# Three attention layers on eight cores: transposed scores seven steps behind the scores, maxima transposed first, their two copies issued from two queues

## The chip, the cores and the metric

The kernel runs on all 8 cores of one Trainium2 chip. Each core takes one of the 8 sequences (512 tokens by 256 features) and runs the same program; the cores do not talk to each other. The metric is the device time of one execution in microseconds (us), that of the slowest core.

## The reference, cut to what matters

A block of two cross attentions and one self attention (16 heads of 16 features each), with a mixture of eight SwiGLU experts behind the self attention and a mixture of eight low-rank experts at the end:

```
x = x + tanh(g_xattn[0]) * attention(layernorm(x), ctx, mask)          # layer 0 of the kernel
h = xf + attention(rmsnorm(xf));  h = h + moe(rmsnorm(h))               # layer 1 and the expert stage; xf = layernorm(x)
x = x + tanh(g_ffn[0]) * h
x = x + tanh(g_xattn[1]) * attention(layernorm(x), ctx)                # layer 2
x = x + tanh(g_ffn[1]) * lora_moe(layernorm(x))
# attention: softmax(q k^T / sqrt(16)) v per head, then the output projection
```

## The kernel before, in words

Each attention layer is one loop of 46 steps (`STEPS`). The heads are taken in 8 pairs (`PAIRS`), and each pair has four steps, one for each 128 queries or keys, so there are 32 scoring steps. The five engines run this loop as five instruction streams in program order, tied by semaphores; the table of step numbers at the head of the file says what stands in which step.

In step i, TensorE does the following.

- `score` (L866; `score_alone`, L850, in the first two pairs): the scores of queries by keys, one matmul for each of the two heads. VectorE takes the row maximum of each (`neg_max`, L1400).
- The task "N" (L733), in steps 5, 9, 13, ..., 33 (`N_AT`): when the four steps of a pair are scored, GpSimd splits the 16 columns of maxima into a high and a low part (L594, L596), TensorE transposes them, and ScalarE copies the 16 rows out of PSUM (`max_rows`, L1098; the program calls the tile `gates_t`). For the last pair VectorE does this copy. Two DMAs (`start_max`, L389) then lay the rows, one for each head of the pair, into the stack of queries, beside the features.
- `score_again` (L896), of scoring step e = i - `LAG`: the same scores transposed, keys by queries, with the maximum already subtracted by those extra rows. ScalarE takes the exponential of the two heads (L1183), which gives the probabilities in the form that the next product wants. The first step of a pair waits for the pair's two copies (`max_loaded`).
- `weigh` (L944), of scoring step i - `LAG` - 2: probabilities times values. After every second pair ScalarE copies the result out of PSUM (`copy_out`, L1139) between the two exponentials of a step.

The numbers `PV_AT`, `O_COPY_AT` and most of the others follow `LAG`; `N_AT` does not. The scores and the transposed maxima go through a ring of four PSUM banks (`M_RING`, order in `RING_ORDER`). The transposed scores of the two heads go through three banks (`E_BANK`), so that `score_again` of step e waits until the first of the two exponentials of step e - 1 is done:

```
E_BANK = [(3, 4, 6)[e % 3] if e < WIDE_FROM else (2, 4, 6, 3)[(e - WIDE_FROM) % 4] for e in range(UNITS)]
backs = [last_unit + 1 - E_BACK[last_unit]] if E_BACK[last_unit] else []
```

Some matmuls on the identity (`keep_clock`, L902) fill the first steps, in which TensorE would pause. In the text below, A(e) is the start of `score_again` of scoring step e on TensorE and X(e) the start of its first exponential on ScalarE.

Of the kernel before, what the change touches and what calls it, by code (L numbers as in the profile page):

```python
# [45 lines left out]
SIDES = 2  # L46
# [9 lines left out]
MASKED_LAYER = (True, False, False)  # L56
UNITS = H * NT
SCORE_STEPS = UNITS // SIDES
LAG = 8
STEPS = 46  # L60
V_TILES = (1, 1, 2)
LAST_V = [NT // tiles - 1 for tiles in V_TILES]

V_AT = {0: (4, 5, 6, 7), 1: (4, 6, 8, 9)}
B_AT = 9
DIRECT = (2, 2, 2)
SECOND_LOW_AT = 0
LATE = ({("K", 1): 2}, {("Q", 1): 2}, {("Q", 1): 1})
# [4 lines left out]
N_AT = [NT * i + 5 for i in range(PAIRS)]  # L73
N_BY_DVE = (PAIRS - 1,)
PV_AT = [[LAG + NT * i + kt + 2 for kt in range(NT)] for i in range(PAIRS)]
O_COPY_AT = [PV_AT[2 * g + 1][-1] + (g == NG - 1) for g in range(NG)]
PROBS = 8
O_AT = [35, 36, 39, 43]
OT_AT = [38, 44]

RESIDUAL_AT = [37, 40]
FIRST_CHUNK_AT = [42, 42, 43, 43]
WEIGHTS_AT = (8, 12, 16)
EXPERT_AT = 36
SPARE_BANK = 3
PV_BANK = 7
O_BANK = 5
# [1 line left out]
M_RING = (0, 1, 2, 5)  # L89
RING_ORDER = []  # L90
for _i in range(max(N_AT) + 1):
    if _i < SCORE_STEPS:
        RING_ORDER += [("M", SIDES * _i + _side) for _side in range(SIDES)]
    if _i in N_AT:
        RING_ORDER.append(("N", N_AT.index(_i)))
RING_BANK = {user: M_RING[k % len(M_RING)] for k, user in enumerate(RING_ORDER)}
RING_BACK = {user: RING_ORDER[k - len(M_RING)] if k >= len(M_RING) else None for k, user in enumerate(RING_ORDER)}
M_BANK = [RING_BANK["M", u] for u in range(UNITS)]
# [9 lines left out]
WARM_NO_WEIGHING = ((3, 1), (1, 1), (3, 3))  # L108
WARM_STEPS = ({}, {1: 1, 2: 1, 5: 1}, {i: 1 + (i > 4) for i in range(LAG)})
WARM_PARTS = 4  # L110
# [49 lines left out]
def shared_schedule():  # L160
# [14 lines left out]
    for layer in range(LAYERS):  # L175
        at = {}
        for i, step in enumerate(V_AT.get(layer, ())):
            at[step] = [("V", i)]
# [10 lines left out]
        if PIECED[layer]:  # L189
            at[K_PIECES - 1] = [(PIECED[layer], 1, 6)]  # L190
        at[STEPS - 1] = [("Y", pair, pair) for pair in range(NT // 2)]
        during[layer] = at
# [22 lines left out]
def build(nc, ins, out_d):  # L215
# [10 lines left out]
    def x_act_of(task):  # L226
        return act_reads[x_index[task] + 1]
# [127 lines left out]
    x_made, x_act, x_dve = sems("x_made x_taken_by_act x_taken_by_dve")  # L355
# [27 lines left out]
                                  qk_part[HALF * side:HALF * side + HALF, op, part, c, :].bitcast(F32)  # L383
                                  ).then_inc(stack_loaded[c], 16)

    def start_max(eng, layer, i):
        for side in range(SIDES):
            row = HALF * side + max_row(layer)
            eng.dma_start(q_stack[row:row + 2, i, :].rearrange("r (t q) -> r t q", t=NT).bitcast(F32),  # L389
                          max_rows[2 * NT * side:2 * NT * side + 2 * NT, :].bitcast(F32)).then_inc(max_loaded[i], 16)  # L390
# [54 lines left out]
    def _(sp):  # L445
# [13 lines left out]
        def load_max(layer, i):  # L459
            if i in N_BY_DVE:  # L460
                sp.wait_ge(x_dve, x_dve_of((layer, "N", i)))
            else:
                sp.wait_ge(x_act, x_act_of((layer, "N", i)))
            start_max(sp, layer, i)

        def load_expert(e):
            if e >= 3:
# [207 lines left out]
    def _(pe):  # L675
# [98 lines left out]
        def attention(layer):  # L774
            for kind, i, _ in before[layer]:
                if layer == 0 and i == 0 and kind in WARM_AT_FIRST:
                    pe.wait_ge(const_loaded, 16)
                    keep_clock(WARM_AT_FIRST[kind])
                task(layer, kind, i)
                if layer and (kind, i) == ("T", 1):  # L780
                    keep_clock(WARM_PARTS)
            for i in range(STEPS):
                if i < NT * DIRECT[layer]:
                    score_alone(layer, i)
                elif i < SCORE_STEPS:
                    score(layer, i)
                if PIECED[layer] and i < K_PIECES:
                    task(layer, PIECED[layer], 1, i)
                if i in N_AT:
                    task(layer, "N", N_AT.index(i))  # L790
                if i in WARM_STEPS[layer]:
                    keep_clock(WARM_STEPS[layer][i], SPARE_BANK)
                if 0 <= i - LAG < SCORE_STEPS:
                    score_again(layer, i - LAG)
                for pair in range(PAIRS):
                    for kt in range(NT):
                        if PV_AT[pair][kt] == i:
                            weigh(layer, pair, kt)
                for kind, k, _ in during[layer].get(i, ()):
                    if (kind, k) == ("Y", 0):  # L800
                        keep_clock(WARM_CLOSING, WARM_CLOSING_BANK)
                    if kind not in ("N", "K", "Q"):
                        task(layer, kind, k)
                for pair in range(NT // 2):
                    if RESIDUAL_AT[pair] == i:
                        add_residual(layer, pair)
                for t in range(NT):
                    if FIRST_CHUNK_AT[t] == i:
                        add_first_chunk(layer, t)
# [257 lines left out]
    def _(act):  # L1067
# [73 lines left out]
        def attention(layer):  # L1141
            if layer == 0:
                act.wait_ge(const_loaded, 16)
                act.activation(gates4[:, :], const("g"), ACT.Tanh).then_inc(gate_made, 1)
                rows = slice(0, FILL_AT + 4)
                levels = const("fill_levels", rows)
                act.wait_ge(mask_loaded, 16)
                act.activation(fill_rows[rows, :], mask_b[rows, :], ACT.Identity, scale=levels[:, 0:1],
                               bias=levels[:, 1:2]).then_inc(fill_made, 1)
                for c in range(NC):  # L1150
                    take(0, "C", c)
                for m, kind in enumerate(KINDS_W[:2]):
                    act.wait_ge(w_loaded[kind], 16)
                    act.activation(w_part[0][:, m], w_raw[:, m], ACT.Copy).then_inc(w_high, 1)
            for kind, i, _ in before[layer]:
                if kind == "C":
                    continue
                take(layer, kind, i)
                if (layer, kind, i) == (0, "T", 1):
                    act.wait_ge(w_loaded["V"], 16)  # L1160
                    act.activation(w_part[0][:, 2], w_raw[:, 2], ACT.Copy).then_inc(w_high, 1)
                if kind == "Q" and i < DIRECT[layer]:
                    take_alone(layer, i)
                if (layer, kind, i) == (0, "Q", 0):
                    start_stack(act, *STACKED_BY_ACT)
                    take_alone(0, 1)
                if (layer, kind, i) == (2, "Q", 1):
                    act.activation(exp_early[:, :], pair_pick[:, 0:1], ACT.Exp)
            for i in range(STEPS):
                e = i - LAG  # L1170
                if i in N_AT:
                    take(layer, "N", N_AT.index(i))
                    if i == N_AT[0]:
                        act.wait_ge(x_act, x_act_of((layer, "N", 0)))
                        start_max(act, layer, 0)
                if 0 <= e < SCORE_STEPS:
                    pair, kt = e // NT, e % NT
                    slot = e % PROBS
                    after(act, pv_done, SCORE_STEPS * layer + e - PROBS + 1)
                    for side in range(SIDES):  # L1180
                        n = UNITS * layer + SIDES * e + side
                        act.wait_ge(kq_scored, n + 1)
                        act.activation(probs[:, slot, side, :], ps[:, E_BANK[SIDES * e + side], :], ACT.Exp,  # L1183
                                       scale=SCALE).then_inc(exped, 1)
                        if side == 0 and i in O_COPY_AT[:NG - 1]:
                            copy_out(layer, O_COPY_AT.index(i))
                if i in WEIGHTS_AT and layer + 1 < LAYERS:
                    start_weights(act, layer + 1, KINDS_W[WEIGHTS_AT.index(i)])
                if i == EXPERT_AT and layer == 0:
                    act.dma_start(raw[0], ins["exp_w"][0]).then_inc(raw_loaded[0], 16)  # L1190
                if i == O_COPY_AT[NG - 1]:
                    if layer == 1:
                        act.wait_ge(exped, 2 * UNITS)
                        next(first_expert)
                    copy_out(layer, NG - 1)
                    if layer == 1:
                        for _ in range(3):
                            next(first_expert)
                for kind, k, _ in during[layer].get(i, ()):
                    if kind != "N":  # L1200
                        take(layer, kind, k)
                    if (layer, kind, k) == (1, "OT", NC - 1):
                        for _ in first_expert:
                            pass
# [389 lines left out]
```

## Time and profile before

| | |
|---|---|
| median of 3 runs | 414.79 us (414.47 to 414.93) |
| the profiled execution | 414.93 us, its slowest core's span 413.0 us; spans of the cores 411.0 to 413.0 us |
| busy in that span | TensorE 394.2 us, VectorE 287.0, ScalarE 204.7, GpSimd 136.8 |
| granted TensorE clock | 1.00 on every core, the upper of its two levels (2.4 GHz) |
| the three attention loops | about 18 to 89 us, 99 to 167 us and 322 to 388 us of the span |

The profile is of one execution and of its slowest core, core 2. Its times are microseconds from the start of the span. A row of the timeline has the start, the duration, the engine, the line, the operation, what is written and read with the shapes, the count of instructions that were merged into the row, and in brackets how long the engine had been idle and which instruction ended that idle time. PE is TensorE, ACT ScalarE, DVE VectorE, POOL GpSimd; ACTq and SPq are the DMA issues of ScalarE's and of the SyncE's instruction stream.

### The profile page before, as it was taken

To read this page: it belongs to the slowest core of one execution; us is meant where nothing else is said; L and a number is where in the kernel's file an instruction comes from. 1 tells how busy PE (TensorE), PEld (TensorE's weight loads), DVE (VectorE), ACT (ScalarE), POOL (GpSimd) and SP (SyncE) were. 2 spreads that over 40 slices of the span, in tenths; PEclk is the share of its full clock that TensorE was granted. 3 is DMA by queue.
4 is the path that set the end of the run, shared out by engine and by line. 5 is a ranking of instruction groups with operands and counts; after the bars stand their busy time and mean duration, and the time that the engine had idled before them with its cause. 6 is when DMAs were issued, how large, how long until landed. Compare 5 with 4: busy or idle time off the path is not lost.

```text
span 413.0 us, 7279 instructions; the slowest of 8 cores (411.0 to 413.0 us)
## 1 busy us (share of the span) xinstructions
PE 394.2 (95%) x2710; PEld 268.5 (65%) x2710; DVE 287.0 (69%) x548; ACT 204.7 (50%) x383; POOL 136.8 (33%) x155
## 2 busy tenths in 40 slices
PE   3999999999999999899999999999999999999997
PEld 3655443486644335778888888888898553334876
DVE  4586997246889942679776777777766889962546
ACT  2524888724188886545333242332211448886252
POOL 2501445004144404255464463645220117310002
PEclk9999999999999999999999999999999999999999
DMA  6294400402530002910042140300213400000001
GB/s 192 71 197 137 131 3 4 153 8 87 188 88 27 3 3 71 310 77 3 0 154 106 48 152 19 135 2 0 102 61 100 154 2 5 4 3 0 2 0 52
DMA packets 10918, 29.47 MB, mean 71 GB/s; under 512 B 1764, under 2 KB 2660, under 8 KB 9860
## 3 DMA queue, kind: packets, MB, share of 16 engines
q1 hardware_dynamic: 9496, 25.31, 19.1%
q10 hardware_dynamic: 1388, 3.70, 3.1%
q8 instruction: 22, 0.36, 0.4%
q14 instruction: 12, 0.10, 0.1%
HBM read 18.52 MB, written 0.52 MB: 46 GB/s over the span
## 4 chain that ended last, share of the span: by engine, by line
PE 86%; DVE 5%; ACT 4%; issue 2%; DMA 1%; ACTq 0%; POOL 0%; SPq 0%; DVEq 0%; POOLq 0%
PE ps L964 21%; PE ps L944 12%; PE ps L981 11%; PE ps L896 8%; PE ps L866 7%; PE ps L902 5%; PE ps L709 4%; PE ps L850 3%; DVE neg_max L1400 2%; ACT probs L1183 2%; PE ps L739 2%; PE ps L750 1%; PE ps L922 1%; PE ps L1011 1%; PE ps L721 1%
## 5 line engine op out<-in xcount | busy, mean ns | idle before, releaser
L1400 DVE TENSOR_REDUCE neg_max<-ps 128x1 f32<-128x512 f32 x192 | 122.0, 686 | 18.7 <-PE ps L866 9.6
L1183 ACT ACTIVATE probs<-ps 128x512 f32<-128x512 f32 x192 | 103.9, 598 | 27.8 <-PE ps L896 27.2
L944 PE MATMUL ps<-probs,v_aug 128*32 128x256 f32 x768 | 61.3, 391 | 2.1 <-ACT w_raw L1139 1.1
L1219 ACT ACTIVATE o_t<-ps 128x512 f32<-128x512 f32 x32 | 19.1, 597 | 81.3 <-PE ps L964 81.3
L964 PE MATMUL ps<-x_part,stacks 128*128 128x512 f32 x192 | 46.6, 392 | 0.0
L964 PE MATMUL ps<-x_part,odd_space 128*128 128x512 f32 x192 | 46.5, 391 | 0.0
L896 PE MATMUL ps<-stacks 50*128 50x512 f32 (+1 forms) x192 | 44.9, 461 | 1.3 <-ACT probs L1183 1.3
L594 POOL CAST max_parts<-neg_max 128x8 fp32r<-128x8 f32 x24 | 4.5, 190 | 112.3 <-DVE neg_max L1400 112.3
L964 PEld LDWEIGHTS ps<-x_part,stacks 128*128 128x128 f32 x192 | 35.1, 188 | 7.2 <-ACT x_part L1084 0.2
L964 PEld LDWEIGHTS ps<-x_part,odd_space 128*128 128x128 f32 x192 | 35.1, 188 | 6.7
L902 PE MATMUL ps<-consts 128*128 128x128 f32 x218 | 32.1, 290 | 6.4 <-DMA consts<-in_consts 6.4
L866 PE MATMUL ps<-stacks 48*128 48x512 f32 (+1 forms) x144 | 35.7, 491 | 0.0
L902 PEld LDWEIGHTS ps<-consts 128*128 128x128 f32 x218 | 28.5, 200 | 10.4 <-DMA consts<-in_consts 6.4
L944 PEld LDWEIGHTS ps<-probs,v_aug 128*32 128x32 f32 x768 | 15.4, 107 | 26.4 <-issue 13.7
L866 PEld LDWEIGHTS ps<-stacks 48*128 48x128 f32 (+1 forms) x144 | 13.4, 183 | 26.9 <-DVE neg_max L1400 23.9
L896 PEld LDWEIGHTS ps<-stacks 50*128 50x128 f32 (+1 forms) x192 | 18.4, 183 | 15.1 <-issue 6.0
L981 PEld LDWEIGHTS ps<-stacks,qk_part 128*128 128x128 f32 x192 | 25.1, 191 | 1.6 <-POOL qk_part L645 0.4
L981 PE MATMUL ps<-stacks,qk_part 128*128 128x256 f32 x192 | 25.6, 283 | 0.0
L981 PE MATMUL ps<-odd_space,odd_hid 128*128 128x256 f32 x128 | 25.1, 282 | 0.0
L850 PE MATMUL ps<-qk_part,odd_space 64*128 64x512 f32 x144 | 22.9, 425 | 1.7 <-DVE neg_max L1400 1.2
L981 PEld LDWEIGHTS ps<-odd_space,odd_hid 128*128 128x128 f32 x128 | 20.8, 191 | 0.5
L1469 DVE TENSOR_TENSOR o_raw<-o_t,ps 128x512 f32<-128x512 f32 x16 | 11.0, 688 | 14.0 <-PE ps L964 14.0
(175 smaller groups left out, 589.3 us busy)
## 6 DMA issues: line engine op xcount, KB each, us to landing
stacks<-qk_part SPq DMA_DIRECT2D x68, 128.0 KB, 2.9
probs<-in_exp_w SPq DMA_DIRECT2D x5, 1536.0 KB, 8.5
raw<-in_exp_w SPq DMA_DIRECT2D x2, 1536.0 KB, 9.0
w_raw<-in_att_w ACTq DMA_DIRECT2D x6, 256.0 KB, 2.7
raw<-in_exp_w ACTq DMA_DIRECT2D x1, 1536.0 KB, 7.1
raw<-in_lora_w SPq DMA_DIRECT2D x2, 512.0 KB, 4.3
w_raw<-in_att_w SPq DMA_DIRECT2D x3, 256.0 KB, 7.2
wo<-in_att_w SPq DMA_DIRECT2D x3, 256.0 KB, 3.5
```

The lines of the kernel that those rows point to most:

```text
L709: last = pe.matmul(out, w_part[wp][:, m, c, tile(i)], data[ap][:, c, :], start=(n, c) == (0, 0), stop=(n, c) == (K_PIECES - 1, NC - 1))
L850: last = pe.matmul(banks[side], q_alone[at, pair, qp, t * P:t * P + P], qk_part[at, 1, kp, 0, :], start=n == 0 and not MASKED_LAYER[layer] ...
L866: pe.matmul(ps[:, M_BANK[SIDES * i + side], :], q_stack[at, pair, t * P:t * P + P], k_stack[at, pair, :], start=True, stop=True).then_inc( ...
L896: pe.matmul(ps[:, E_BANK[SIDES * i + side], :], k_stack[at, pair, kt * P:kt * P + P], q_stack[at, pair, :], start=True, stop=True).then_in ...
L902: pe.matmul(ps[:, bank, 0:P], ident, ident, start=True, stop=True)
L944: last = pe.matmul(ps[at:at + VW, PV_BANK, cols], v_aug[:, kt, SIDES * pair + side, :], probs[:, (NT * pair + kt) % PROBS, side, QH * half ...
L964: last = pe.matmul(dst[:, f % 2, :], part(e, wp, which)[:, c * FF + f * P:c * FF + f * P + P], x_part[ap][:, c, :], start=k == 0, stop=k == 5)
L981: last = pe.matmul(ps_y[:, t % 2, 0:D], hid_part[e % 2][ap][:, f, t * P:t * P + P], part(e, wp, 2)[:, f * D:f * D + D], start=k == 0, stop ...
L1183: act.activation(probs[:, slot, side, :], ps[:, E_BANK[SIDES * e + side], :], ACT.Exp, scale=SCALE).then_inc(exped, 1)
L1219: act.activation(silu[:, f % 2, :], ps_g[:, f % 2, :], ACT.Silu).then_inc(silu_made, 1)
L1400: dve.tensor_reduce(neg_max[:, pair % 2, side, t:t + 1], ps[:, M_BANK[SIDES * i + side], :], AX.X, ALU.max, negate=True).then_inc(maxed, 1)
L1469: dve.tensor_tensor(hid[f % 2][:, :], silu[:, f % 2, :], ps_u[:, f % 2, :], ALU.mult)
```

## The change

`LAG` is 7 where it was 8, and everything that follows it or is counted behind it (values times probabilities, output transposes, residual, closing) stands one step earlier, so the loop has 45 steps. In a step that has the task "N", this transpose now stands ahead of the scores of the step, on TensorE and in the ring of banks. Of a pair's two small DMAs, SyncE still issues the first; the second is issued by ScalarE's stream, behind its own copy of the rows (pairs 1 to 6 of each layer; for pair 0 ScalarE issued both before and does still, for pair 7 SyncE issues both as before).

```diff
-LAG = 8
-STEPS = 46
+LAG = 7
+STEPS = 45
-V_AT = {0: (4, 5, 6, 7), 1: (4, 6, 8, 9)}
-B_AT = 9
+V_AT = {0: (4, 5, 6, 7), 1: (4, 6, 7, 8)}
+B_AT = 8
...
 for _i in range(max(N_AT) + 1):
+    if _i in N_AT:
+        RING_ORDER.append(("N", N_AT.index(_i)))
     if _i < SCORE_STEPS:
         RING_ORDER += [("M", SIDES * _i + _side) for _side in range(SIDES)]
-    if _i in N_AT:
-        RING_ORDER.append(("N", N_AT.index(_i)))
...
-    def start_max(eng, layer, i):
-        for side in range(SIDES):
+    def start_max(eng, layer, i, sides):
+        for side in sides:
...
-            start_max(sp, layer, i)
+            start_max(sp, layer, i, (0, 1) if i in N_BY_DVE else (0,))
...
             for i in range(STEPS):
+                if i in N_AT:
+                    task(layer, "N", N_AT.index(i))
                 if i < NT * DIRECT[layer]:
                     score_alone(layer, i)
                 elif i < SCORE_STEPS:
                     score(layer, i)
...
-                if i in N_AT:
-                    task(layer, "N", N_AT.index(i))
...
                     take(layer, "N", N_AT.index(i))
-                    if i == N_AT[0]:
-                        act.wait_ge(x_act, x_act_of((layer, "N", 0)))
-                        start_max(act, layer, 0)
+                    if i not in (N_AT[n] for n in N_BY_DVE):
+                        n = N_AT.index(i)
+                        act.wait_ge(x_act, x_act_of((layer, "N", n)))
+                        start_max(act, layer, n, (0, 1) if n == 0 else (1,))
```

On TensorE, in the middle of layer 0, the stretch around the maxima of pair 2 was this (L866 scores, L733 the transposed maxima, L896 the transposed scores, L944 probabilities by values):

```order
L944 MATMUL ps<-probs,v_aug 32x256 x4
L866 MATMUL ps<-stacks 128x512 x2
L733 MATMUL ps<-consts,max_parts 16x128
L896 MATMUL ps<-stacks 128x512 x2
L944 MATMUL ps<-probs,v_aug 32x256 x4
```

In the changed kernel the same stretch is this:

```order
L944 MATMUL ps<-probs,v_aug 32x256 x4
L733 MATMUL ps<-consts,max_parts 16x128
L866 MATMUL ps<-stacks 128x512 x2
L896 MATMUL ps<-stacks 128x512 x2
L944 MATMUL ps<-probs,v_aug 32x256 x4
```

The transpose has moved from between the two kinds of scores to behind the product with the values.

On ScalarE, in layer 0, from the exponentials (L1183) before the copied maxima (L1098) of pair 3 to those behind them, with what each instruction waits for; L1139 copies a result out:

```order
L395 DMA w_raw<-in_att_w 128x512 [waits w_low]
L1098 ACTIVATE gates_t<-ps 16x128 [waits max_loaded2,x_made]
L1183 ACTIVATE probs<-ps 128x512 [waits kq_scored,pv_done]
L1139 ACTIVATE o_raw<-ps 128x512 [waits pv_done]
L1183 ACTIVATE probs<-ps 128x512 [waits kq_scored]
```

In the changed kernel, where the exponentials have line L1184:

```order
L1184 ACTIVATE probs<-ps 128x512 [waits kq_scored,pv_done]
L1139 ACTIVATE o_raw<-ps 128x512 [waits pv_done]
L1184 ACTIVATE probs<-ps 128x512 [waits kq_scored]
L395 DMA w_raw<-in_att_w 128x512 [waits w_low]
L1098 ACTIVATE gates_t<-ps 16x128 [waits max_loaded2,x_made]
L389 DMA stacks<-gates_t 2x4x128 [waits x_taken_by_act]
L1184 ACTIVATE probs<-ps 128x512 [waits kq_scored,pv_done]
L1184 ACTIVATE probs<-ps 128x512 [waits kq_scored]
```

A DMA has come in between the copied maxima and the exponentials, and it waits for that copy to be done. The copy of a result has moved from the step that has the maxima to the step ahead of it, which is so for pairs 3 and 5 of each layer (and for pair 7, whose maxima VectorE copies).

## Rows read from the trace of the kernel before

**Rows 1.** The page: busy time by engine; the chain that ended last.

```profile
PE 394.2 (95%) x2710; PEld 268.5 (65%) x2710; DVE 287.0 (69%) x548; ACT 204.7 (50%) x383; POOL 136.8 (33%) x155
...
PE 86%; DVE 5%; ACT 4%; issue 2%; DMA 1%; ACTq 0%; POOL 0%; SPq 0%; DVEq 0%; POOLq 0%
```

**Rows 2.** Timeline, layer 0, steps 20 to 23, around the maxima of pair 4.

```profile
53.12 0.50 PE L896 MATMUL ps<-stacks 52*128 52x512 f32 x2
53.55 0.64 PE L944 MATMUL ps<-probs,v_aug 128*32 128x256 f32 x8
...
53.68 1.09 ACT L1183 ACTIVATE probs<-ps 128x512 f32<-128x512 f32 x2 [0.22 <-PE ps L896]
54.12 0.51 PE L866 MATMUL ps<-stacks 50*128 50x512 f32 x2
...
54.87 0.27 ACT L1098 ACTIVATE gates_t<-ps 16x128 fp32r<-16x128 f32 x1
...
55.35 1.09 ACT L1183 ACTIVATE probs<-ps 128x512 f32<-128x512 f32 x2 [0.22 <-PE ps L896]
...
56.10 0.40 PE L896 MATMUL ps<-stacks 52*128 52x512 f32 x2
...
57.33 0.41 PE L896 MATMUL ps<-stacks 52*128 52x512 f32 x2
```

**Rows 3.** Timeline, layer 0, steps 16 to 19, maxima of pair 3 with a result copied.

```profile
47.46 0.44 PE L896 MATMUL ps<-stacks 52*128 52x512 f32 x2
...
49.62 0.60 ACT L1183 ACTIVATE probs<-ps 128x512 f32<-128x512 f32 x1 [0.21 <-PE ps L896]
...
50.16 0.60 ACT L1139 ACTIVATE o_raw<-ps 128x512 f32<-128x512 f32 x1
...
50.65 1.57 ACT L1183 ACTIVATE probs<-ps 128x512 f32<-128x512 f32 x3
...
51.81 0.47 PE L896 MATMUL ps<-stacks 52*128 52x512 f32 x2
```

**Rows 4.** Issues of the small DMAs: duration ns min/median/max, first and last start.

```profile
L389 SPq DMA_DIRECT2D stacks<-gates_t x42: 598/610/679, 38.4 to 370.7; - x42
L389 ACTq DMA_DIRECT2D stacks<-gates_t x6: 621/649/1200, 29.8 to 331.3; - x6
```

**Rows 5.** Timeline, ScalarE, layer 0, step 5: pair 0's two DMAs.

```profile
29.50 0.27 ACT L1098 ACTIVATE gates_t<-ps 16x128 fp32r<-16x128 f32 x1 [1.15 <-PE ps L733]
29.80 1.88 ACTq L389 DMA_DIRECT2D stacks<-gates_t  x2
31.73 0.38 ACT L1093 ACTIVATE v_aug<-ps 128x256 f32<-128x256 f32 x1 [1.96 <-issue]
```

**Rows 6.** Timeline, layer 0, steps 31 to 33, where the scores have ended.

```profile
69.03 1.08 ACT L1183 ACTIVATE probs<-ps 128x512 f32<-128x512 f32 x2 [0.16 <-PE ps L896]
...
69.77 0.51 PE L896 MATMUL ps<-stacks 52*128 52x512 f32 x2 [0.27 <-ACT probs L1183]
...
70.20 0.64 PE L944 MATMUL ps<-probs,v_aug 128*32 128x256 f32 x8
...
70.81 0.27 PE L733 MATMUL ps<-consts,max_parts 128*16 128x128 f32 x1
...
71.01 0.50 PE L896 MATMUL ps<-stacks 52*128 52x512 f32 x2
```

**Rows 7.** DMA, 55 to 58 us: GB/s in 40 equal slices of 0.075 us.

```profile
GB/s 0 0 0 0 0 0 0 0 0 0 0 0 0 0 0 0 0 0 14 41 0 0 0 0 0 0 0 246 27 0 0 0 0 0 0 0 0 0 0 0
```

**Rows 8.** Timeline, layer 2, the split maxima of pair 0, and two transposed scores.

```profile
329.06 0.96 PE L850 MATMUL ps<-qk_part,odd_space 64*128 64x512 f32 x6
329.22 0.20 POOL L596 TENSOR_TENSOR max_parts<-neg_max,max_parts 128x8 fp32r<-128x8 f32 x1
...
335.19 0.50 PE L896 MATMUL ps<-stacks 50*128 50x512 f32 x2
...
339.31 0.41 PE L896 MATMUL ps<-stacks 50*128 50x512 f32 x2
```

More of the change, by code:

```diff
@@ L77 @@
 PROBS = 8
[L78 to L82, printed above, removed]
+O_AT = [34, 35, 38, 42]
+OT_AT = [37, 43]
+RESIDUAL_AT = [36, 39]
+FIRST_CHUNK_AT = [41, 41, 42, 42]
 WEIGHTS_AT = (8, 12, 16)
-EXPERT_AT = 36
+EXPERT_AT = 35
 SPARE_BANK = 3
```

## The prediction, made before the changed kernel ran

> **What bounds the kernel now.** I read the page first, then the chain that ended last, then the timeline of the attention loops. TensorE is busy 394.2 of 413.0 us and 86% of the chain is TensorE's; ScalarE has 4% of it [rows 1]. So a microsecond counts only if TensorE stands still or does more. The two halves of the question are then: what stillness of TensorE does the change remove, and what new stillness does it make.
>
> In the middle of a loop the reader is to see two engines that hand work to each other with next to no slack. A(14) to A(15) is 57.33 - 56.10 = 1.23 us, an ordinary step. ScalarE's part of it: X(13) starts at 55.35 and A(14), which needs that first exponential and its bank, at 56.10, 0.75 later [rows 2]. How short this can get is seen where TensorE really waits for ScalarE: the exponential starts at 69.03, the transposed scores at 69.77, 0.74 later, with 0.27 us of idle time put down to ScalarE [rows 6]. 0.75 against 0.74: TensorE does not wait for the exponentials in the middle of the loop, but it has no reserve either. That is the row on which the forecast rests: whatever makes the exponentials of one step later makes TensorE later by nearly as much.
>
> **One step less of lag.** A layer has 32 steps with scores and 32 with transposed scores, and now seven instead of eight steps with the one alone at either end. All matmuls stay, so what can be won is only the idle or filler time of one first and one last step, less what comes in their place. Layer 2, whose first steps hold the least other work: the maxima of pair 0 are split by 329.22 + 0.20 = 329.42, and the scores of step 5 start at 329.06 [rows 8]. Now the transpose comes first, so it waits until about 329.5 and the scores until 329.7, 0.6 later than before. From the scores of step 5 to A(0) it was 335.19 - 329.06 = 6.13 us; one step less, taken at the ordinary 1.23, gives A(0) at 329.7 + 6.13 - 1.23 = 334.6: 0.6 us won. At the other end the step that goes had 0.27 us of idle time on TensorE [rows 6], and the scores that now fall among full steps fill it again, so I count nothing there. Layer 0 is full of other matmuls in its first steps and wins by a like walk about 0.4; in layer 1, where VectorE is later with pair 0's maxima, the wait for the split eats it (0.0). Sum of the three: 1.0 us won before the second point below bites at pair 1. The bounds: nothing, and 0.6 + 0.27 in every layer, 2.6.
>
> **Transpose ahead of the scores.** In the last steps it already stands behind the product with the values: that product starts at 70.20, the transpose at 70.81, the transposed scores at 71.01 [rows 6]. Without a transpose the next matmul starts 0.57 behind the product (53.55 to 54.12), so it costs 0.81 - 0.57 = 0.24. Between scores and transposed scores it costs more: A(12) to A(14) is 2.98, two ordinary steps 2.46 [rows 2], so 0.5. The move frees 0.2 to 0.3 us of TensorE per pair; it is worth that only where TensorE is what is waited for, so for nothing if ScalarE is later, which is the next point.
>
> **The second transfer from ScalarE's stream.** This is new work on the engine without reserve: six instructions per layer, pairs 1 to 6 (pair 0 had it). Each waits for ScalarE's own copy to be done, is issued, and only then may the stream go on to the step's exponentials. What that costs is seen at pair 0 in layer 0: copy done at 29.50 + 0.27 = 29.77, the two DMAs from 29.80 to 31.68, and the next ScalarE instruction at 31.73, with 1.96 us idle before it [rows 5]. So 0.03 before, the issue, 0.05 behind. One issue of this DMA takes 0.62 to 1.20 us from ScalarE, 0.65 in the median, 0.61 from SyncE [rows 4]; I take 0.65, since SyncE's stream issues its own beside it in most of the six rows too.
>
> A plain pair, on the numbers of pair 4 [rows 2]. Exponentials of the step before at X(12) = 53.68; two of them take 1.09, one 0.60, so the next ScalarE instruction can start 0.49 + 0.49 later, at 54.66. The maxima are transposed by then. Copy to 54.93, wait 0.03, issue 0.65 to 55.61, and X(13) at 55.66 instead of 55.35. Then A(14) at 55.66 + 0.74 = 56.40 instead of 56.10: **0.3 us later**. TensorE's own way, shorter by 0.2, would be there at 55.9, so its saving is swallowed.
>
> A pair with a copied result, pairs 3 and 5. Before, the result is copied between the exponentials of the maxima's own step: 49.62, 50.16, 50.65, and A(8) to A(11) is 51.81 - 47.46 = 4.35 [rows 3]. Now the result stands one step ahead of the maxima, so ScalarE has to do exponential, result, exponential, copy of maxima and issue in a row: from A, 0.5 to X (as 53.12 to 53.68), 0.54 to the result, 0.49 to the second exponential, 0.49 to the copy, 0.27 + 0.03 + 0.65 + 0.05 to the next X, 0.74 to the next but one A: 3.76, and one ordinary step of 1.23 gives 5.0: **0.65 us later**. Both kinds have bounds: if the DMA held the stream 0.33 us less, plain pairs would cost nothing and the others 0.3; if it held it 1.20, as the longest row, 0.55 more each.
>
> Per layer: pairs 2, 4, 6 at 0.3 and pairs 3, 5 at 0.65 are 2.2 us; pair 1 at about 0.45, an estimate between the two kinds, since TensorE is just then the earlier one by what the shorter lag won: 2.65. Three layers: 7.9.
>
> **The transfers themselves.** They must land before the first transposed scores of the pair. In the row of pair 4 the copy ends at 55.14, the first transfer's bytes move in slices 18 and 19 of 40 (56.35 to 56.50) and the second's in 27 and 28 (57.03 to 57.18) [rows 7]: each is moved in 0.15 us, and 0.65 apart, which is one issue. From two queues both would move about 1.25 us behind the copy. With the copy done at 54.93 that is 56.3, and the transposed scores that want them come one ordinary step behind the delayed 56.40, at 57.6. So this is hidden, at no cost.
>
> The Trainium skill speaks against the split: "DMA: Bandwidth & Descriptors", section "Rules for kernel authors", says of two transfers to disjoint partition halves not to bother, as they share the same engines and serialize, and that spreading DMAs over queues saves only issue time. [rows 7] agree with the second half: one issue is what lies between the two. By the first half the second copy would land no sooner than from one queue, 0.65 later. Here that is 54.93 + 1.4 + 0.65 = 57.0 against a need at 57.6, which leaves my sum as it is; in the faster rival below the need is at 55.9 + 1.23 = 57.1, so by the rule that rival would have no reserve left, and I give it 0.13 instead of 0.15.
>
> For pair 7 SyncE still issues both behind VectorE's copy, and the need comes a step sooner; the transpose at 70.81 would have its second transfer moved by about 70.81 + 0.6 + 2.04 = 73.4 (2.04 is 57.18 - 55.14), and the transposed scores that want it come behind two steps of about 1.2 and an output transpose, at about the same time. I take 0 and keep 0.25 per layer as a bound.
>
> **The sum.** -1.0 + 7.9 = +6.9 us against the profiled execution's own 414.93, which is 0.14 above the median of the runs, so 421.7 by the median's measure.
>
> **The rivals.**
> *ScalarE hides the issue, faster.* If the exponentials are not held up, or TensorE has more reserve than the 0.01 us between 0.75 and 0.74, the change gives what it removes: 1.0 in the first steps, 0.2 per pair at 18 pairs (3.6), and the six results that no longer meet the maxima in one step, about 0.2 each (1.2): 414.8 - 5.8 = 409. For it: ScalarE is busy only 204.7 of 413.0 us [rows 1]. Against it: the 1.96 us behind the DMA in [rows 5]. It decides from a hold of the stream below about 0.2 us where I count 0.73.
> *It cancels.* The issue holds the stream 0.33 us less than I count: plain pairs free, six pairs at 0.3 and three pairs 1 at 0.2 make 2.4, and the gain in the first steps is nearer its bound of 2.6 than my 1.0: no change, 414.8.
> *The two streams' issues get in each other's way.* Both wake at the same copy. If ScalarE's issue then takes 1.20, as the longest of its six, 18 times 0.55 more: 432.
>
> **How the numbers follow.** A difference under 0.2%, 0.8 us, can hardly be told from none in this measurement. Chances: my forecast 0.70 (its own range 417 to 426), faster 0.13, cancels within 0.2% 0.07, the long issue 0.10. The likeliest gives 421.7. Below 414 I leave 0.13, above 426 0.07, so the range is 414 to 426. Slower: 0.70 + 0.10 = 0.80.
>
> **What would show it.** On ScalarE, a DMA issue of 0.6 to 0.7 us behind the copied maxima in 18 places and the next exponential 0.05 behind its end; idle time of TensorE like the 0.27 us of [rows 6], put down to the exponentials, in each of these 18 places; an A to A over two steps of about 3.3 around the maxima of plain pairs where it was 2.98, and 5.0 over three where a result is copied. I am wrong if exponentials start while the issue is still going on, or if TensorE shows no new idle time there; if the transposed scores wait for the transfers instead, the mechanism is another.

## The result, and the profile after

The changed kernel takes 442.86 us (median of 4 runs, 436.57 to 457.38) against 414.86 for the kernel before on the same chip: a ratio of 1.0594, 95% interval 1.0498 to 1.0689. The forecast was 421.7 with a range of 414 to 426: the direction was right, and the time lies far outside the range. In two of the four runs the cores of one die were more disturbed than the other's; the ratio leaves those out, and so do all differences below, for which the changed kernel counts with its other two runs, 436.57 and 442.34: 439.5 on average, 24.6 us more than before.

Read first, the cores one by one, in the profiled execution (436.57 us): span, and mean granted clock of TensorE.

```profile
core 0: 429.9 us, clock 0.968
core 1: 420.8 us, clock 1.000
core 2: 434.6 us, clock 0.953
core 3: 421.1 us, clock 0.996
core 4: 427.8 us, clock 0.972
core 5: 421.6 us, clock 1.000
core 6: 422.3 us, clock 0.996
core 7: 420.2 us, clock 1.000
```

Before, all eight cores were at 1.000 and between 411.0 and 413.0 us. So there are two results in one. Cores that kept the full clock end at 420.2 to 421.6, about 9 us later than before; the forecast, less the 1.9 us around the span, was 419.8. The other cores are later the lower their clock is, and the time is that of the slowest: core 2, another 13.8 us behind core 1. In the run of 442.34 us it was another core: core 1 at a clock of 0.938 and 440.4 us, five others at 1.000 and 419.7 to 421.2.

**The nine microseconds.** Core 1, layer 0, in the timeline: the pair with a copied result that answers to [rows 3], then the plain pair that answers to [rows 2].

```profile
50.05 0.61 ACT L1184 ACTIVATE probs<-ps 128x512 f32<-128x512 f32 x1
50.53 0.25 ACT L1098 ACTIVATE gates_t<-ps 16x128 fp32r<-16x128 f32 x1
50.81 0.66 ACTq L389 DMA_DIRECT2D stacks<-gates_t  x1
51.58 1.08 ACT L1184 ACTIVATE probs<-ps 128x512 f32<-128x512 f32 x2 [0.79 <-PE ps L944]
52.22 0.49 PE L896 MATMUL ps<-stacks 52*128 52x512 f32 x2 [0.80 <-ACT probs L1184]
...
56.35 0.25 ACT L1098 ACTIVATE gates_t<-ps 16x128 fp32r<-16x128 f32 x1
56.63 0.62 ACTq L389 DMA_DIRECT2D stacks<-gates_t  x1
57.35 1.08 ACT L1184 ACTIVATE probs<-ps 128x512 f32<-128x512 f32 x2 [0.75 <-PE ps L896]
58.00 0.51 PE L896 MATMUL ps<-stacks 52*128 52x512 f32 x2 [0.23 <-ACT probs L1184]
```

The reader is to see the copy, the issue, the exponentials 0.10 to 0.11 us behind the issue's end, and TensorE's transposed scores waiting for them, 0.80 and 0.23 us. (The releaser behind the exponentials names TensorE; it had long been done, what ended last is the issue.) First the waits of TensorE on that core for the exponentials (how long in total, how often, the longest), then the issues of these small DMAs on core 2, the core of [rows 4], which they answer:

```profile
PE ps L896 <- ACT probs L1184: 7.8, 18, 0.8
```

```profile
L389 ACTq DMA_DIRECT2D stacks<-gates_t x24: 620/622/1201, 28.7 to 387.4; - x24
L389 SPq DMA_DIRECT2D stacks<-gates_t x24: 598/612/679, 39.2 to 393.7; - x24
```

7.8 us in 18 waits, where core 1 had 1.3 in 4 before. The 18 are not quite the 18 places of the forecast: at 16 of them TensorE waits for 0.2 to 0.8 us, at pairs 1 and 2 of layer 0 for 0.14 and 0.06. The issue takes 0.62 in the median: two queues issuing at once did not lengthen it.

**The rest is the clock.** The page's row for the granted clock of core 2, 40 slices of 10.9 us, and its share of the chain, which answers to [rows 1]:

```profile
PEclk9999999999999999999999999999999955579999
...
PE 83%; ACT 6%; DVE 4%; issue 3%; ACTq 2%; DMA 1%; POOL 0%; SPq 0%; DVEq 0%; POOLq 0%
```

And core 2 beside core 1 in the first steps of layer 2 (busy time of PE, PEld, DVE, ACT, POOL; then the granted clock):

```profile
341.00:344.00 3.00, 2.60 (x21) 1.42 (x21) 2.37 (x4) 2.13 (x5) 0.21 (x2) 1.00 0.01 3
344.00:347.00 3.00, 2.49 (x22) 0.85 (x16) 1.50 (x3) 2.17 (x4) 0.00 (x0) 0.80 0.01 3
347.00:350.00 3.00, 3.00 (x17) 0.89 (x16) 1.54 (x3) 1.08 (x2) 1.05 (x3) 0.50 0.02 5
```

```profile
341.00:344.00 3.00, 2.60 (x22) 1.14 (x20) 2.31 (x4) 1.80 (x5) 0.00 (x0) 1.00 0.01 3
344.00:347.00 3.00, 2.50 (x28) 1.05 (x24) 1.78 (x3) 2.31 (x5) 0.00 (x0) 1.00 0.01 3
```

Both stand still for 0.4 and 0.5 us in two stretches running; then core 2 falls to 0.50, the lower of the two levels (1.2 GHz where 1.00 is 2.4 GHz), and stays there until about 387 us, core 1 stays at 1.00. At the lower level TensorE has no idle time in these rows and is simply slow, so a busy share shows nothing of it; the clock row does. The same steps are where most of it happens: five of the eight cores (0, 2, 3, 4 and 6) fall between 343.8 and 346.1 us of their spans, for a few us or for up to 41. No single stand of these transposed scores is longer than 0.8 us. The Trainium skill, "TensorE: Matmul & The Clock Gate", section "A second HAM failure mode: psum-queue depth-cycling", tells of a kernel whose frequent micro-idles between groups of matmuls made the gate swing between its two levels; the rows agree, with 0.50 and 1.00 as the levels.

### The profile page after: what moved, and what is told of

It reads as the page before. It is cut to its first block, busy times and chain, and to the rows that moved or that the text cites. A ratio compares the mean times of both kernels' runs of the same rounds, so it can differ in the third digit from the quotient of the medians.

```text
span 434.6 us, 7271 instructions; the slowest of 8 cores (420.2 to 434.6 us)
## 1 busy us (share of the span) xinstructions
PE 412.6 (95%) x2706; PEld 271.1 (62%) x2706; DVE 287.7 (66%) x548; ACT 203.6 (47%) x383; POOL 136.7 (31%) x155
## 4 chain that ended last, share of the span: by engine, by line
PE 83%; ACT 6%; DVE 4%; issue 3%; ACTq 2%; DMA 1%; POOL 0%; SPq 0%; DVEq 0%; POOLq 0%
PE ps L964 20%; PE ps L944 12%; PE ps L981 11%; PE ps L896 8%; PE ps L866 6%; PE ps L902 5%; ACT probs L1184 4%; PE ps L850 4%; PE ps L709 4%; DVE neg_max L1401 2%; ACTq L389 2%; PE ps L739 2%; PE ps L721 1%; PE ps L750 1%; PE ps L922 1%
## 5 line engine op out<-in xcount | busy, mean ns | idle before, releaser
L1184 ACT ACTIVATE probs<-ps 128x512 f32<-128x512 f32 x192 | 104.5, 597 | 53.1 <-PE ps L896 47.6
L944 PE MATMUL ps<-probs,v_aug 128*32 128x256 f32 x768 | 69.7, 438 | 0.4
L896 PE MATMUL ps<-stacks 50*128 50x512 f32 (+1 forms) x192 | 47.9, 494 | 6.1 <-ACT probs L1184 5.5
L866 PE MATMUL ps<-stacks 48*128 48x512 f32 (+1 forms) x144 | 41.2, 569 | 0.0
L944 PEld LDWEIGHTS ps<-probs,v_aug 128*32 128x32 f32 x768 | 16.0, 113 | 33.0 <-issue 18.1
L866 PEld LDWEIGHTS ps<-stacks 48*128 48x128 f32 (+1 forms) x144 | 15.3, 208 | 29.9 <-DVE neg_max L1401 23.4
L896 PEld LDWEIGHTS ps<-stacks 50*128 50x128 f32 (+1 forms) x192 | 20.9, 210 | 19.5 <-ACT probs L1184 13.8
L1470 DVE TENSOR_TENSOR fill_f<-o_t,ps 128x512 f32<-128x512 f32 x16 | 11.0, 687 | 14.0 <-PE ps L964 13.9
```

The source lines that it names most:

```text
L866: pe.matmul(ps[:, M_BANK[SIDES * i + side], :], q_stack[at, pair, t * P:t * P + P], k_stack[at, pair, :], start=True, stop=True).then_inc( ...
L896: pe.matmul(ps[:, E_BANK[SIDES * i + side], :], k_stack[at, pair, kt * P:kt * P + P], q_stack[at, pair, :], start=True, stop=True).then_in ...
L944: last = pe.matmul(ps[at:at + VW, PV_BANK, cols], v_aug[:, kt, SIDES * pair + side, :], probs[:, (NT * pair + kt) % PROBS, side, QH * half ...
L1470: dve.tensor_tensor(hid[f % 2][:, :], silu[:, f % 2, :], ps_u[:, f % 2, :], ALU.mult)
```

## The experiments

Theory H: what costs is ScalarE standing at its DMA issue ahead of its exponentials (the hold). Rival L: the shorter lag, or the maxima ahead of the scores, costs. Theory C: TensorE's new standing still is what lets its clock fall. "Stands" below are the waits of the transposed scores, all causes added.

**Both transfers back on SyncE, all else as changed** (`sp_both`)

```diff
-            start_max(sp, layer, i, (0, 1) if i in N_BY_DVE else (0,))
+            start_max(sp, layer, i, (0, 1))
...
-                    if i not in (N_AT[n] for n in N_BY_DVE):
+                    if i == N_AT[0]:
```

> The changed kernel with one thing undone: both transfers of pairs 1 to 6 are issued by SyncE again; the lag of seven and the N step ahead of the scores stay. Theory H (ScalarE's own DMA issue stands ahead of its exponentials, TensorE waits for them, and the granted clock falls on cores where it waited): no ACTq issue of about 0.62 us inside the loop, copy and exponentials back to back, granted clock 1.00 on all eight cores, 411 to 415 us (the 415 if the second transfer, landing some 0.6 us later than the first, is waited for). Rival L (the shorter lag or the earlier N step is to blame: the transposed scores now wait for the transfers' landing): 420 us or more, with waits of TensorE's transposed scores for SyncE's transfers in place of those for ScalarE.

417.99 us, ratio 1.0072 (1.0059 to 1.0086), clock 1.000 on all cores. By the ratios, ScalarE's issue with all that it brings accounts for 21.6 of the 24.6 us. But 3 us remain, outside what H gave: the second transfer is waited for.

```profile
PE ps L896 <- DMA stacks<-gates_t: 2.9, 7, 0.4
PE ps L896 <- ACT probs L1183: 0.5, 3, 0.2
```

```profile
56.56 0.25 ACT L1098 ACTIVATE gates_t<-ps 16x128 fp32r<-16x128 f32 x1
57.04 1.08 ACT L1183 ACTIVATE probs<-ps 128x512 f32<-128x512 f32 x2 [0.23 <-PE ps L896]
...
59.25 0.50 PE L896 MATMUL ps<-stacks 52*128 52x512 f32 x2
```

From the copy's end, 56.81, to the transposed scores is 2.44 us; in the case of the copied result it is 53.76 against 51.31, 2.45. At lag seven, with both transfers from one queue, that is the landing, and it is not hidden.

**ScalarE's issue alone, on the kernel before** (`act_only`: lag eight, N behind the scores)

```diff
-            start_max(sp, layer, i)
+            start_max(sp, layer, i, (0, 1) if i in N_BY_DVE else (0,))
...
+                    if i not in (N_AT[n] for n in N_BY_DVE):
+                        n = N_AT.index(i)
+                        act.wait_ge(x_act, x_act_of((layer, "N", n)))
+                        start_max(act, layer, n, (0, 1) if n == 0 else (1,))
```

> The kernel before with one thing added: the second transfer of pairs 1 to 6 is issued by ScalarE behind its N copy; the lag stays eight and the N step stays behind the scores. Theory H: the hold is there as in the changed kernel, 0.2 to 0.8 us of standing still of TensorE per pair, 420 to 424 us on cores whose clock stays 1.00, and 425 to 445 us in all if some cores drop. Rival L: without the shorter lag the exponentials have the slack to take the issue, 414 to 416 us and clock 1.00 everywhere.

425.16 us, ratio 1.0234 (1.0215 to 1.0253). Cores at 1.000 end at 420.3 to 422.0, core 6 at 0.987 and 425.6. As H said: without the lag or the moved transpose, the nine microseconds are all there, and a core falls (in two of the five runs that the ratio counts; in the other three every core has 0.999 or 1.000, and the time is 423.6 to 424.3).

**N ahead of the scores alone, and the lag of seven alone** (`n_ahead`, `lag7_only`). `n_ahead` is the kernel before with the lines below moved, and the place in the ring of banks with them; `lag7_only` is `sp_both` without that move:

```diff
+                if i in N_AT:
+                    task(layer, "N", N_AT.index(i))
                 if i < NT * DIRECT[layer]:
```

> The kernel before with the N step ahead of the step's scores, alone: lag eight, both transfers from SyncE. Theory H: the copy comes up to 0.4 us earlier, nothing else moves, 411 to 415 us, clock 1.00. Rival L (the N step ahead splits the scores' work so that TensorE waits at it): 417 us or more.

> The kernel before with the lag of seven alone: N stays behind the scores, both transfers stay on SyncE. With the N step ahead of the scores the lag of seven cost 3 us, at waits of up to 0.44 us for the second transfer's landing. Theory: N behind puts the copies some 0.3 to 0.4 us later, which adds that much to each of the 18 waits of pairs 1 to 6: 421 to 426 us, waits of 0.6 to 0.9 us for SyncE's transfers; and if standing still is what lowers the granted clock whoever causes it, some core falls below 1.00. Rival (the place of N does not matter): 417 to 419 us, clock 1.00.

414.78 us, ratio 0.9996 (0.9987 to 1.0006): moving the transpose is free and worth nothing by itself. Lag seven with N behind: 419.17 us, ratio 1.0115 (1.0096 to 1.0135), core 1 waiting 4.0 us for transfers in 11 waits of up to 0.4. That is below the 421 to 426 expected: the place of N is worth 1.2 us at lag seven by the medians (419.17 against 417.99) and 1.8 by the ratios, a third or less of what I reckoned. The clock kept to 0.999 or 1.000, but for one core at 0.992 in one run.

**The changed kernel with its stands filled** (`after_filled`), and with as many matmuls two steps later (`filled_elsewhere`, the same with `+ 3` for `+ 1`)

```diff
+            held = [n for n in range(1, PAIRS - 1) if N_AT[n] + 1 == i + LAG]
+            if held:
+                pe.wait_ge(exped, UNITS * layer + SIDES * i + 1 - E_BACK[SIDES * i])
+                keep_clock(3 if N_AT[held[0]] - 1 in O_COPY_AT else 1, E_BANK[SIDES * i])
```

> The changed kernel with matmuls of no use (the kernel's own clock-keeping ones, 1 in plain pairs, 3 in pairs with a copied result) put on TensorE ahead of the transposed scores that wait behind each N step of pairs 1 to 6; the hold itself stays. Theory C (the granted clock falls because TensorE stands still there): all eight cores keep 1.00 and end alike, 420 to 424 us. Rival (the clock falls for another reason, or because of the stands at the first steps of layer 2, which are left as they are): some cores still show 0.95 to 0.97 and the slowest ends 10 us or more behind the others, 432 us or more.

> The changed kernel with the same extra matmuls as the run that filled the stands (1 in plain pairs, 3 in pairs with a copied result), but put two steps later, where TensorE does not stand. Theory C (the granted clock falls because TensorE stands still behind the N steps): the stands of 0.2 to 0.8 us are all there, so some cores show 0.95 to 0.99 and the slowest ends 5 us or more behind the median; cores at 1.00 take 422 to 426 us, in all 428 to 448 us. Rival W (more matmuls, wherever, keep the clock): all cores at 1.00, 423 to 427 us.

Filled: 425.17 us, 424.98 to 425.65 over five runs, ratio 1.0248 (1.0235 to 1.0262), all eight cores at 1.000 and between 420.9 and 423.8. Filled elsewhere: 445.46 us, ratio 1.0655 (1.0627 to 1.0684), four cores between 0.984 and 0.992.

The stand behind the copied result with the fill (L906) in it, core 1; ScalarE is as late as ever, 0.79 us:

```profile
52.95 0.66 ACTq L389 DMA_DIRECT2D stacks<-gates_t  x1
53.49 0.94 PE L906 MATMUL ps<-consts 128*128 128x128 f32 x6
53.71 1.09 ACT L1188 ACTIVATE probs<-ps 128x512 f32<-128x512 f32 x2 [0.79 <-PE ps L948]
54.36 0.50 PE L900 MATMUL ps<-stacks 52*128 52x512 f32 x2
```

And core 0 with the fill elsewhere, falling at 50 to 57 us:

```profile
50.00:57.00 7.00, 6.13 (x45) 2.00 (x45) 4.25 (x7) 4.55 (x10) 1.54 (x2) 0.78 0.16 49
57.00:64.00 7.00, 7.00 (x37) 3.24 (x35) 2.71 (x5) 2.85 (x6) 2.22 (x4) 0.50 0.01 4
```

Work of no use made the changed kernel 14 us faster (11 and 17 by its two runs), and only where TensorE stood; elsewhere the same work makes even cores at 1.000 some 11 to 12 us later (they end at 432.0 to 433.3) and the clock falls all the same. Theory C holds, and W falls.

**Another kind of hold: copies in place of the issue** (`hold_by_act`, then `hold_long` with both lines; on `sp_both`)

```diff
+                    elif i < N_AT[PAIRS - 1]:
+                        act.activation(x_part[0][:, 0, :], consts[:, 0:S], ACT.Copy)
+                        act.activation(x_part[0][:, 1, 0:S // 2], consts[:, 0:S // 2], ACT.Copy)
```

> The changed kernel with both transfers of pairs 1 to 6 back on SyncE and, where ScalarE issued the second one, a copy on ScalarE of a 128x512 tile of constants that nobody reads (about 0.62 us, as such copies take elsewhere in this program). No transfer is issued by ScalarE there. Theory H (what costs is the 0.65 us for which ScalarE stands ahead of its exponentials, whatever fills it): as the changed kernel, 420 to 423 us on cores whose clock stays 1.00 and the slowest core well behind them, 430 to 445 us in all. Rival Q (ScalarE's queue, or two queues writing at once, costs): no more than with both transfers on SyncE, 416 to 419 us and clock 1.00.

> The changed kernel with both transfers of pairs 1 to 6 on SyncE, and in the place of ScalarE's issue two copies on ScalarE that nobody reads, 128x512 and 128x256. The one copy alone put the exponentials only some 0.45 us later, since ScalarE's operations overlap, where the issue puts them 0.75 us later; two put them about 0.7 us later. Theory H (the size of the hold decides, whatever fills it; the first 0.2 to 0.4 us are slack): 420 to 424 us on cores at clock 1.00, stands of 0.2 to 0.8 us as with the issue, some cores below 1.00 and the slowest well behind, 425 to 445 us in all. Rival Q (the transfer on ScalarE's queue costs): 418 to 420 us, clock 1.00.

One copy: 418.61 us, ratio 1.0095 (1.0080 to 1.0109), clock 1.000. That missed H by its numbers, and went to Q. Two: 422.22 us, ratio 1.0169 (1.0154 to 1.0183), cores between 418.1 and 420.2. The rows tell why one was too little (core 1; first `hold_by_act`, then `hold_long`):

```profile
55.65 0.25 ACT L1098 ACTIVATE gates_t<-ps 16x128 fp32r<-16x128 f32 x1
55.81 0.61 ACT L1177 ACTIVATE x_part<-consts 128x512 fp32r<-128x512 f32 x1
...
56.33 1.05 ACT L1185 ACTIVATE probs<-ps 128x512 f32<-128x512 f32 x2
```

```profile
55.75 0.25 ACT L1098 ACTIVATE gates_t<-ps 16x128 fp32r<-16x128 f32 x1
...
55.91 0.61 ACT L1177 ACTIVATE x_part<-consts 128x512 fp32r<-128x512 f32 x1
56.43 0.40 ACT L1178 ACTIVATE x_part<-consts 128x256 fp32r<-128x256 f32 x1
56.74 1.05 ACT L1186 ACTIVATE probs<-ps 128x512 f32<-128x512 f32 x2
57.36 0.50 PE L896 MATMUL ps<-stacks 52*128 52x512 f32 x2 [0.20 <-ACT probs L1186]
```

ScalarE's operations overlap: a copy of 0.61 put the next one only 0.52 later (55.81 to 56.33), two 0.83 later; from the copy of the maxima to the exponentials it is 0.68, 0.99 and, with the issue, 1.00 (56.35 to 57.35). With the hold made as long as the issue's, 6.5 us of stands on core 1 and the lateness are back, without any transfer on ScalarE's queue: so a hold alone, whatever fills it, makes most of the lateness. It does not make all of what H gave: the cores end on average 2 us earlier than those at full clock in the changed kernel (420.2 to 421.6), and a clock far down did not come, the lowest core was at 0.996. What the difference is was not tried; that a transfer on ScalarE's queue costs by itself is spoken against by the next run.

**The same issue behind the exponentials** (`act_late`: `act_only` with the issue moved down; `after_late`: the changed kernel with that move)

```diff
                             copy_out(layer, O_COPY_AT.index(i))
+                if i in N_AT[1:PAIRS - 1]:
+                    act.wait_ge(x_act, x_act_of((layer, "N", N_AT.index(i))))
+                    start_max(act, layer, N_AT.index(i), (1,))
```

> The kernel before (lag eight, N behind the scores) with the second transfer of pairs 1 to 6 issued by ScalarE as in the run that did this one part alone, but behind the two exponentials of that step where it was ahead of them. Theory H1 (ScalarE has some 0.2 us of slack in a step, so the 0.65 us cost the same wherever they stand): 422 to 427 us, ScalarE's exponentials one step later are late in place of those of this step. Rival H2 (it is the place ahead of the exponentials that costs; the issue is hidden elsewhere): 414 to 417 us, clock 1.00.

> The changed kernel whole (lag seven, N ahead of the scores, the second transfer of pairs 1 to 6 on ScalarE), with the issue behind that step's two exponentials in the order of ScalarE's instructions where it was ahead of them. Theory H2 (in the run at lag eight with the issue put there, it started about 0.27 us behind the copy's end, while the two exponentials that had been handed on ran, and cost nothing): no hold, the second transfer is issued 0.3 to 0.4 us earlier than as SyncE's second, so that the waits of up to 0.44 us for its landing, worth about 3 us at lag seven, go: 411 to 415 us, clock 1.00 on every core. Rival (at lag seven the scores of this step are not there in time, the exponentials are handed on late and the issue with them): 418 us or more, with waits for ScalarE's transfers at the transposed scores.

`act_late`: 415.08 us, ratio 1.0007 (0.9997 to 1.0016). The same six issues per layer that cost 10 us ahead of the exponentials cost nothing behind them; H1, my own sum over ScalarE's slack, is refuted. `after_late`: 413.95 us, ratio 0.9974 (0.9965 to 0.9983), no core below 0.999. It is faster than both kernels, by 0.9 us against before. Core 1 of it:

```profile
54.31 0.25 ACT L1098 ACTIVATE gates_t<-ps 16x128 fp32r<-16x128 f32 x1
54.59 0.61 SPq L389 DMA_DIRECT2D stacks<-gates_t  x1
...
54.79 0.60 ACT L1183 ACTIVATE probs<-ps 128x512 f32<-128x512 f32 x1 [0.23 <-PE ps L896]
54.85 0.62 ACTq L389 DMA_DIRECT2D stacks<-gates_t  x1
55.29 0.59 ACT L1183 ACTIVATE probs<-ps 128x512 f32<-128x512 f32 x1
...
56.77 0.49 PE L896 MATMUL ps<-stacks 52*128 52x512 f32 x2
```

The issue stands behind two exponentials in the program and runs beside the first of them: it starts at 54.85, 0.06 behind the first exponential's start and before the second one has begun. Both had been handed on to the engine, and the issue goes on while they run. The Trainium skill, "Perfetto Trace Analysis", section "Sequencer Loop", describes it so: a sequencer pushes engine instructions into a queue and starts control instructions itself. The rows agree: 1.09 us of queued exponentials hide a 0.62 us issue; ahead of them the issue waits for the copy's end and finds the queue empty. The second transfer is now issued 0.29 us behind the copy's end, where SyncE alone issues it behind the first, and in the plain pair shown the scores that need it start at 56.77, 2.21 behind the copy's end, without waiting: core 1 waits 0.2 us for transfers in all, where `sp_both` waited 2.9.

**Standing still without ScalarE** (`sp_chained`: `sp_both`, but the second transfer is issued when the first has landed)

```diff
-            start_max(sp, layer, i, (0, 1))
+            start_max(sp, layer, i, (0,))
+            if i not in N_BY_DVE:
+                sp.wait_ge(max_loaded[i], 16 * (SIDES * layer + 1))
+            start_max(sp, layer, i, (1,))
```

> The changed kernel with both transfers of pairs 1 to 6 on SyncE, and the second one issued only when the first has landed. No hold on ScalarE; the second transfer lands about 1.05 us later (3.45 us behind the copy's end, by estimate from 1.74 and 1.69), and TensorE stands that much longer at the transposed scores of each of 18 pairs: 434 to 440 us on cores at clock 1.00. Theory C (TensorE's standing still lowers the granted clock, whoever causes it): some cores fall below 1.00 in the attention loops, 445 to 470 us in all. Rival (only what ScalarE does lowers it): clock 1.00 on all cores, all within 3 us.

464.07 us, ratio 1.1109 (1.1090 to 1.1128). In the profiled execution core 5, at 0.995, ends at 436.2; the others lie between 0.889 and 0.981 and end at 438.9 to 462.1. In the two quickest runs, 460.38 and 461.29 us, it is alike: the lowest cores are at 0.899 and 0.903. Both halves as C said: ScalarE issues nothing there, and the clock falls furthest of all.

```profile
core 2: 462.1 us, clock 0.889
...
core 5: 436.2 us, clock 0.995
```

All runs, with the stands of core 1 in us (core 5 for the last two rows, where core 1 had lost clock), and the lowest clock of a core in the profiled execution:

| run | stands | lowest clock | us, median | ratio |
|---|---|---|---|---|
| after_filled | 0.4 | 1.000 | 425.17 | 1.0248 |
| after_late | 0.6 | 0.999 | 413.95 | 0.9974 |
| before | 1.3 | 1.000 | 414.8 | 1 |
| n_ahead | 1.3 | 0.996 | 414.78 | 0.9996 |
| act_late | 1.5 | 1.000 | 415.08 | 1.0007 |
| sp_both | 3.4 | 1.000 | 417.99 | 1.0072 |
| hold_by_act | 3.4 | 1.000 | 418.61 | 1.0095 |
| lag7_only | 4.8 | 0.999 | 419.17 | 1.0115 |
| act_only | 6.3 | 0.987 | 425.16 | 1.0234 |
| hold_long | 6.5 | 0.996 | 422.22 | 1.0169 |
| changed kernel | 8.0 | 0.953 | 442.86 | 1.0594 |
| filled_elsewhere | 8.3 | 0.984 | 445.46 | 1.0655 |
| sp_chained | 24.2 | 0.889 | 464.07 | 1.1109 |

## Why the prediction was wrong, by its own steps

- **"TensorE does not wait for the exponentials in the middle of the loop, but it has no reserve either."** Right: nearly every hold came through as a wait of TensorE, 16 of 18 on core 1 with 0.2 us or more.
- **"One issue of this DMA ... I take 0.65", and 0.03 and 0.05 around it.** Right in size: 0.62 to 0.66, and 0.75 to 0.79 us idle ahead of the exponentials where the forecast counted 0.73.
- **"0.3 us later" and "0.65 us later".** Single pairs scatter, the sum is near. On core 1 the plain pair 4 takes 3.12 us from A(13) to A(15), where A(12) to A(14) was 2.98 and about 3.3 was forecast; the pairs with a copied result take 5.24 (A(8) to A(11)) and 4.99 (A(16) to A(19)), where they took 4.38 and 4.41 and 5.0 was forecast. (The 0.5 from A to X in that sum is 0.56 in the rows it names.) Pairs 2 to 6 together, A(3) to A(23), are 7.0 us longer over the three layers (mean of cores 1, 5 and 7, which kept the clock); 6.6 was forecast.
- **"1.0 us won" by the shorter lag.** The size came, the place did not, so that is luck. `after_late`, which has the shorter lag without the hold, wins 0.9. But over its eight cores only 0.2 us of the gain is there at A(3) of the three layers; 1.1 is won between A(3) and A(23), where the forecast counted nothing.
- **"So this is hidden, at no cost"** of the transfers. Right for the changed kernel (0.2 us on core 1), and `after_late`, where the exponentials are not late, has the same 0.2. From two queues the second's bytes began to move 0.17 us behind the first's (58.07 and 57.89 on core 1, copy done at 56.60), not the 0.65 that the forecast gave for the case that splitting wins nothing. Where one queue issues both, as in `sp_both`, the same reckoning falls short: I counted until the second transfer's bytes had moved, 2.04 us behind the copy. In `sp_both` they had moved 2.06 behind it, and TensorE was let go 2.44 behind it. Hence the 3 us that `sp_both` costs.
- **The rivals.** Hiding the issue gives 413.95, so 409 was not to be had from that. The long issue, 432, lies nearest to the measured time, but its mechanism did not come: the issue stayed at 0.62. And the chances did not fit each other: 432 had 0.10, all above 426 only 0.07.
- **The sum, "-1.0 + 7.9 = +6.9 us".** On cores that keep the clock the change costs 8.9 us (core 1, 411.9 to 420.8), 2 us more than the terms. Most of that is lost up to A(3): 1.6 us over the three layers (mean of cores 1, 5 and 7, from 0.5 to 2.8), where the forecast has 0.35, its 1.0 won and three times 0.45 for pair 1. Another 0.4 is in pairs 2 to 6, and 0.4 in the steps from A(23) to A(31), where it counted nothing.
- **The step that failed** is the first paragraph's "a microsecond counts only if TensorE stands still or does more". It prices a stand at its own length. A row of stands also lets the granted clock fall, and then TensorE works at the lower level for up to 41 us, on some cores; and the slowest of eight counts. Nothing in the sum or among the rivals had a term for it. `after_filled` prices it: with the same holds and next to no stands the kernel takes 425.17, so about 14 of the 24.6 us are the clock's, and 10 the hold's with its filling. In the profiled execution alone the slowest core is 13.8 us behind one that kept the clock.
- **The kernel before could have warned:** it issues matmuls of no use in first steps with little work (`keep_clock`, `WARM_STEPS`), and none at the places where the new stands came.

What stays open: which core falls, and for how long. Cores 1 and 2 had like stands in layer 2 and only one fell; `hold_long` stands as much as `act_only` and fell less (0.996 against 0.987 in the profiled executions); and why a short row of stands brings a long time at the lower level was not tried.

## What to carry to other kernels

Price a new wait of TensorE twice: by its length, and by the granted clock that it can cost on the slowest core; read the clock of every core before any other view, and where a stand can't be removed, fill it. A DMA issue on a compute engine is paid for where the engine's queue is empty, as behind a wait for the engine's own last result, and free behind work already handed on: place it behind the operations that others wait for. Where a shorter lag is to be won, reckon a transfer from its issue to the release of who waits, not to its last byte.

## What was not expected of the hardware

Stands of at most 0.8 us each, 8 us in all on a core, cost the kernel some 14 us by the clock; matmuls that nobody reads, put into them, gave it back. ScalarE's copies overlap, so that one shown as 0.61 us delays the next operation by 0.52. And a DMA issue written behind two exponentials started 0.06 us after the first of them had.
